# Projection as one channel-major product, with the residual and sums taken on VectorE

**Trace summary.** How to read it: one execution, slowest core, us unless ns; L and a number is a source line. 1 busy time by engine, 2 the same in 40 slices (tenths; PEclk the granted TensorE clock), 3 DMA queues, 4 the chain that set the end, 5 groups by cost and what they waited for, 6 DMA issues and landing times.

```text
span 1585.6 us, 55156 instructions
## 1 busy us (share of the span) xinstructions
PE 1489.0 (94%) x22810; PEld 1075.1 (68%) x22810; DVE 1131.8 (71%) x1857; ACT 1199.5 (76%) x2016; POOL 1015.5 (64%) x829
## 2 busy tenths in 40 slices
PE   5699999999999999999989999999999999999886
PEld 2377777776677777777566777777667777777555
DVE  4578888876667888876755888887666777777435
ACT  0488899896478888988457898899547988988334
POOL 1278888883138888886106888888313888888200
PEclk8699999998999999999998999999899999999899
DMA  9023222214552223311663322221455112211265
GB/s 239 13 52 92 76 76 75 53 44 89 128 176 69 76 72 93 87 45 35 128 174 95 85 75 76 76 53 43 96 123 164 44 41 52 64 29 35 47 131 172
DMA packets 95218, 134.57 MB, mean 85 GB/s; under 512 B 18808, under 2 KB 68184, under 8 KB 94168
## 3 DMA queue, kind: packets, MB, share of 16 engines
q1 hardware_dynamic: 87656, 126.85, 31.2%
q10 hardware_dynamic: 7408, 5.61, 1.5%
HBM read 78.02 MB, written 27.70 MB: 67 GB/s over the span
## 4 chain that ended last, share of the span: by engine, by line
PE 63%; POOL 10%; ACT 7%; issue 7%; DVE 5%; ACTq 3%; DMA 3%; SPq 2%; POOLq 0%; DVEq 0%
PE ps_t L1075 8%; PE ps_s L1062 7%; PE ps_qk L1045 6%; PE ps_o L1088 6%; PE ps_vy L1096 5%; PE ps_vy L1095 5%; PE ps_qk L1041 5%; PE ps_vy L1051 5%; POOL area L386 5%; PE ps_t L1246 4%; PE ps_qk L1246 2%; ACTq L673 2%; DVE area L811 2%; PE ps_t L1102 2%; PE ps_o L1246 2%
## 5 line engine op out<-in xcount | busy, mean ns | idle before, releaser
L386 POOL TENSOR_TENSOR area<-area,mx 128x768 f32<-128x768 f32 x256 | 376.9, 1472 | 318.0 <-DVE mx L816 316.6
L391 POOL TENSOR_TENSOR area<-area,rc 128x768 f32<-128x768 f32 x256 | 376.7, 1472 | 75.4 <-DVE rc L824 75.4
L811 DVE TENSOR_TENSOR area<-ps_s,bias 128x768 f32<-128x768 f32 x256 | 245.2, 958 | 234.9 <-PE ps_s L1062 233.6
L511 ACT ACTIVATE area<-area 128x768 f32<-128x768 f32 x256 | 214.9, 839 | 80.1 <-POOL area L386 78.0
L816 DVE TENSOR_REDUCE mx<-area 128x12 f32<-128x768 f32 x256 | 244.0, 953 | 8.9
L820 DVE TENSOR_REDUCE sm<-area 128x12 f32<-128x768 f32 x256 | 241.4, 943 | 4.7 <-ACT area L511 4.5
L1075 PE MATMUL ps_t<-idn,area 128*128 128x128 f32 x1536 | 226.6, 284 | 8.9 <-issue 5.4
L515 ACT ACTIVATE area<-ps_t 128x768 f32<-128x768 f32 x256 | 203.8, 796 | 7.5 <-PE ps_t L1075 7.4
L1095 PEld LDWEIGHTS ps_vy<-wp,area 96*128 96x128 f32 x1024 | 165.9, 193 | 63.6 <-issue 62.8
L1088 PEld LDWEIGHTS ps_o<-area,v 128*32 128x32 f32 x6144 | 125.8, 110 | 121.0 <-issue 74.6
L1096 PE MATMUL ps_vy<-dg,xn 96*128 96x96 f32 x1024 | 199.4, 277 | 0.0
(11 more groups left out here) (149 smaller groups left out, 2063.7 us busy)
## 6 DMA issues: line engine op xcount, KB each, us to landing
x<-x SPq DMA_DIRECT2D x64, 408.0 KB, 5.3
out<-x SPq DMA_DIRECT2D x60, 384.0 KB, 4.8
slab<-in_x SPq DMA_DIRECT2D x32, 576.0 KB, 7.0
chunk<-in_x SPq DMA_DIRECT2D x96, 192.0 KB, 2.4
area<-toep SPq DMA_DIRECT2D x96, 128.0 KB, 3.4
slab<-toep SPq DMA_DIRECT2D x80, 128.0 KB, 3.3
slab<-in_x SPq DMA_DIRECT2D x32, 192.0 KB, 6.2
x<-in_x SPq DMA_DIRECT2D x4, 768.0 KB, 16.7
```

The lines of the kernel that those rows point to most:

```text
L386: nc.gpsimd.tensor_tensor(s[i % 4], s[i % 4], mx[i % 4][:].unsqueeze(2).broadcast_to([P, GH, N]), ALU.subtract).then_inc(s_sub, 1)
L391: nc.gpsimd.tensor_tensor(s[i % 4], s[i % 4], rc[i % 4][:].unsqueeze(2).broadcast_to([P, GH, N]), ALU.mult).then_inc(s_p, 1)
L811: tt(s[i % 4].rearrange("p (e j a) k -> p e j (a k)", e=2, a=2), ps_s[:, :, 0:2 * P].rearrange("p j (e n) -> p e j n", e=2), term, ALU.add ...
```

**Timings so far.**

| | before |
|---|---|
| measured, median of three | 1589.11 us |
| profiled execution, its own time | 1587.53 us |
| its span | 1585.6 us |
| busy PE / DVE / ACT / POOL | 1489.0 / 1131.8 / 1199.5 / 1015.5 us |
| mean granted TensorE clock | 0.966 |

**Reference program.**

```python
# x is (4, 96, 128, 128); gn: GroupNorm with 32 groups, no affine part
def window_attention(x):             # windows of 8x8, shifted by 4, 6 heads of 16
    xs = roll(x, (-4, -4)); xw = windows(xs)              # (windows, 64, 96)
    q, k, v = split(xw @ qkv_w.T + qkv_b)
    attn = softmax(q * 16**-0.5 @ k.T + rpb + mask)
    return roll(unwindow(attn @ v @ proj_w.T + proj_b), (4, 4))
def dynamic_conv(x):                 # 7x7, depthwise, one filter per sample
    y = relu(bn(mean(x, (2, 3)) @ w1.T))
    return depthwise(x, y @ w2.T + b2) + bias
x = x + window_attention(gn(x))
x = x + dynamic_conv(gn(x))
```

**Patch.** The projection becomes one product of 512 columns with channels on the partitions, `wp` with a 97th row for the constant and `ot` with a row of ones. VectorE then computes `xn * (1/scale) + y` into `ycm` while it sums over the free axis (`accum_out`), ScalarE squares `ycm` into nothing with a sum of its own, and TensorE transposes `ycm` in four pieces into `ps_vy`, from which VectorE copies to `x1`. The normalisation of units moves from ScalarE to GpSimd, whose running sums go away, and the moment products of TensorE too: they become one reduction of `yst`. The order of work in a unit changes on all engines, the padding of rows stands earlier on ScalarE, and in the output stage the first projection of the next sample uses another bank.

```diff
...
+            def normalise(b, r, q, k):
+
+                pool.wait_ge(s_slab[q], 32 * (ROWS // 2 * b + r + 1))
+                wait_past(pool, s_pass, UNITS * b + KU * (2 * r + q) + k)
+                nc.gpsimd.tensor_tensor(passed[:], ones[:, 0:1], ones[:, 0:1], ALU.subtract).then_inc(s_pass, 1)
+                pairs = UP if k < KU - 1 else UP - 1
+                c0 = 4 * WS * k + SS
+                dst = xn[k].rearrange("c (i y w) -> c i y w", i=UP, w=WS)
+                scaled = lambda o, i: nc.gpsimd.tensor_scalar(o, i, gst[:, 5:6], gst[:, 6:7], ALU.mult, ALU.add)
+                src = slab[q][:, :, c0:c0 + WS * pairs].rearrange("c y (i w) -> c i y w", w=WS)
+                last = scaled(dst[:, 0:pairs, :, :], src)
                 if k == KU - 1:
-                    pool.wait_ge(s_acc, SUMS * b + (KU + 1) * r + KU)
-                    nc.gpsimd.tensor_tensor(acc[:, 0, :, 0:1], acc[:, 0, :, 0:1], view(slice(None), slice(0, 1)), ALU.add)
-                    nc.gpsimd.tensor_tensor(acc[:, 1, :, 0:1], acc[:, 1, :, 0:1], sq0.unsqueeze(2), ALU.add).then_inc(s_acc, 1)
-
-            def row(b, r, last, k0=0):
+                    scaled(dst[:, pairs, :, 0:SS], slab[q][:, :, W - SS:W])
+                    last = scaled(dst[:, pairs, :, SS:WS], slab[q][:, :, 0:SS])
+                last.then_inc(s_xn, 1)
+
+            def row(b, r, q, rr, last, k0=0):
                 for k in range(k0, KU):
+                    ua = UNITS * b + KU * r + k
                     for h in range(2):
                         i = 2 * k + h
-                        n = WG * b + 2 * KU * r + i
+                        n = 2 * ua + h
                         left = 2 * KU - 1 - i if last else AHEAD
-                        if left >= AHEAD:
+                        if h == 1 and left >= AHEAD:
                             sub_max(i + AHEAD, n + AHEAD)
+                        if not last and isinstance(r, int) and r == ROWS - 1 and i == 2:
+                            pool.wait_ge(s_gnok, b + 2)
+                        if h == 0 and not (last and k >= 1):
+
+                            if not (isinstance(ua, int) and ua == 0):
+                                pool.wait_ge(s_yc, ua)
+                            normalise(b, rr if k < 1 or q == 0 else rr + 1, q if k < 1 else 1 - q, (k + 3) % KU)
                         if left >= AHEAD - 1:
                             mult(i + AHEAD - 1, n + AHEAD - 1)
-                        if k0 == 2 and i == 4:
-                            sums(b, 0, 0)
-                        if h == 1 and not (isinstance(r, int) and (r, k) == (0, 0)):
-                            sums(b, r if k > 0 else r - 1, (k - 1) % KU)
+                        if h == 0 and left >= AHEAD:
+                            sub_max(i + AHEAD, n + AHEAD)
...
             def square(b, r, k):
 
                 ua = UNITS * b + KU * r + k
-                act.wait_ge(s_y, ua + 1)
-
-                wait_past(act, s_acc, SUMS * b + (KU + 1) * r + k)
-                view = row_of(r)
-                c0 = UP * k + 1
-                last = nc.scalar.activation(sq, view(slice(None), slice(c0, c0 + UP)), ACT.Square)
-                if k == KU - 1:
-                    last = nc.scalar.activation(sq0.unsqueeze(2), view(slice(None), slice(0, 1)), ACT.Square)
-                last.then_inc(s_sqr, 1)
-
-            def row(b, r, q, rr, last, k0=0, gn=False):
+                act.wait_ge(s_yc, ua + 1)
+                nc.scalar.activation(junk, ycm, ACT.Square, accum_out=sum_at(1, r, k)).then_inc(s_sqr, 1)
...
+            def row(b, r, last, k0=0, gn=False):
 
                 for k in range(k0, KU):
                     ua = UNITS * b + KU * r + k
                     for h in range(2):
                         i = 2 * k + h
                         n = 2 * ua + h
+                        start = isinstance(ua, int) and ua == 0
                         resume = k0 == 2 and i == 4
-                        start = isinstance(r, int) and (r, k) == (0, 0)
+                        if h == 0 and not start and not resume:
+                            evac_ot(ua - 1, (k - 1) % 2)
                         if resume:
-                            wait_past(act, s_ymm, ua - 1)
-                            normalise(b, 0, 1, 0)
-                        if h == 0 and not resume:
-                            if not start:
-                                evac_ot(ua - 1, (k - 1) % 2)
+                            evac_q(ua + 2, 0, ps_s[:, 1, :])
+                        evac_pt(n)
                         if not (last and i + AHEAD - 1 >= 2 * KU):
                             exp(i + AHEAD - 1, n + AHEAD - 1)
-                        evac_pt(n)
                         if h == 0:
-                            if resume:
-                                evac_q(ua + 2, 0)
+                            if not start:
+                                square(b, r if k > 0 else r - 1, (k - 1) % KU)
                             if not (last and k >= 2):
                                 evac_k(ua + 2, k % 2)
-                            if not (last and k >= 1):
-
-                                wait_past(act, s_ymm, ua)
-                                normalise(b, rr if k < 1 or q == 0 else rr + 1, q if k < 1 else 1 - q, (k + 3) % KU)
-                            if resume:
-                                square(b, 0, 0)
                         else:
                             if gn and k == 3:
                                 gn_sqrt(b + 1)
+                            if not (last and k >= 1):
+                                evac_q(ua + 3, (k + 1) % 2)
                             if not (last and k == KU - 1):
                                 evac_v(ua + 1, (k + 1) % 2)
...
+            def finish_y(b, r, k, bank=ps_qk):
+
+                dve.wait_ge(s_ymm, UNITS * b + KU * r + k + 1)
+                stt(ycm, xn[k], gst[:, 15:16], bank[0:C, :], ALU.mult, ALU.add,
+                    accum_out=sum_at(0, r, k)).then_inc(s_yc, 1)
+
             def evac_y(b, r, k):
 
-                ua = UNITS * b + KU * r + k
-                dve.wait_ge(s_ymm, ua + 1)
+                dve.wait_ge(s_yt, UNITS * b + KU * r + k + 1)
                 view = row_of(r)
                 c0 = UP * k + 1
                 src = ps_vy[:, 0:UP * C].rearrange("p (i c) -> p c i", c=C)
                 pairs = UP if k < KU - 1 else UP - 1
-                last = tt(view(slice(None), slice(c0, c0 + pairs)), src[:, :, 0:pairs],
-                          yrow[:, 0, :].unsqueeze(2).broadcast_to([P, C, pairs]), ALU.add)
+                last = nc.vector.tensor_copy(view(slice(None), slice(c0, c0 + pairs)), src[:, :, 0:pairs])
                 if k == KU - 1:
                     for i, at in enumerate((0, BX)):
-                        last = stt(view(slice(None), slice(at, at + 1)), src[:, :, pairs:UP], tokm[:, i:i + 1],
-                                   yrow[:, 1 + i, :].unsqueeze(2), ALU.mult, ALU.add)
+                        last = ts(view(slice(None), slice(at, at + 1)), src[:, :, pairs:UP], tokm[:, i:i + 1], None, ALU.mult)
                 last.then_inc(s_y, 1)
...
+                        start = isinstance(ua, int) and ua == 0
+                        ahead = i + AHEAD
+                        edge = ahead % (2 * KU) == 2 * KU - 1
+                        bottom = isinstance(r, int) and r + ahead // (2 * KU) == ROWS - 1
                         if k0 == 2 and i == 4:
                             wait_past(dve, s_out[0], 32 * b)
                             evac_y(b, 0, 0)
+                        if h == 0:
+                            if not start:
+                                if k0 == 2 and i == 4:
+                                    dve.wait_ge(s_sqr, UNITS * b + 1)
+                                finish_y(b, r if k > 0 else r - 1, (k - 1) % KU)
+                            if left >= AHEAD - 1:
+                                row_sum(i + AHEAD - 1, n + AHEAD - 1)
+                                invert(i + AHEAD - 1, n + AHEAD - 1)
                         if left >= AHEAD:
-                            ahead = i + AHEAD
-                            edge = ahead % (2 * KU) == 2 * KU - 1
-                            bottom = isinstance(r, int) and r + ahead // (2 * KU) == ROWS - 1
                             add_bias(ahead, n + AHEAD, edge, int(bottom))
-                            row_max(ahead, n + AHEAD)
                         if stats and six and i == 6:
                             gn_variance(b + 1, gn_link[0])
+                        if h == 0 and not start:
+                            if isinstance(r, int) and (r, k) == (1, 1):
+                                for j in range(1, BY // 2):
+                                    wait_past(dve, s_out[j], 32 * b)
+                            evac_y(b, r if k > 0 else r - 1, (k - 1) % KU)
+                        if left >= AHEAD:
+                            row_max(ahead, n + AHEAD)
```

(131 more changed lines are left out.)

186 lines of the change are left out of this document (77 added, 109 removed).

**Estimate beforehand.** TensorE set the old pace; the prediction took a 9.66 us loop of one unit over four engines to bound attention. 1589 + 88 - 20 + 2 gave about 1659, shaded to 1655 us, range 1575 to 1700.

**Outcome.** Slower: a run takes 9.8% more time than it did.

The changed kernel took 1747.45 us (median of four, 1743.63 to 1751.81) against 1588.8 us before (median of four): a ratio of 1.0983, 95% interval 1.0954 to 1.1012. It is slower by 158.7 us; the forecast was 1655, range 1575 to 1700. The profiled execution took 1743.63 us, its span is 1741.7 us, at a mean clock of 0.95.

A forecast was written before the change was run, and what follows sets the result against it.

The forecast's parts named there:

- a loop of one unit over four engines: In attention: with the projection ahead of the scores, VectorE, GpSimd and ScalarE work must finish before the next projection; 9.66 us.
- attention was to cost 88 us: Attention: 0.76 us more a unit, over about 116 of the 128 units, adds 88 us.
- TensorE saves about 0.3 us a unit, and it is lost: Attention: one 512-column product (1.03 us) and four transposes (0.5) replace 1.85 us of projection; the loop eats the saving.
- The chain takes 9.66 us, 0.76 above the old unit: Attention: links from projection through finish_y, maximum, subtraction and exp to evac_ot sum to 9.66 us, against 8.90 before.
- the prediction's way to 1535 us: Attention: looser loop, TensorE keeps its pace and saved 0.3 us a unit: 1589 - 35 - 20, about 1535; faster 0.17.
- GpSimd gets no new bound: GpSimd in attention: trades sums (1.03 and 1.0 us) for a normalise of 1.2 to 1.7 us and a small wait.
- Four transitions give back 20 us: Attention to convolution: sums per unit make the moment products (some 4 us) needless; 5 us off each of four transitions.
- The wait for the row of ones costs 2 us: At the kernel's start: waiting for the ones row adds 2 us.

**Why the prediction was wrong.**

It forecast 1655 us within 1575 to 1700; measured were 1747.45. The direction and the main mechanism, a loop of one unit over four engines that is longer than TensorE's work, were right. Three terms of the sum failed: attention was to cost 88 us and cost 131.4, the four transitions from attention to convolution were to give back 20 and cost 15.3, and the start was to cost 2 and cost 14.0, of which one wait is 9 to 11.

**Main cause: the new order closes chains over all four computing engines, one unit long, and they are longer than TensorE's own work.** The projection was moved ahead of the scores, right behind the eviction of the attention output (evac_ot). VectorE's queue runs its follow-up, finish_y (it adds the residual and sums), and the row sum before the bias add and maximum that GpSimd's subtraction and ScalarE's exp need, and exp stands ahead of the evictions that the next projection needs. A unit went from 8.88 to 9.97 us (median), attention from 1065.9 to 1197.3 us: +131.4 of the +156.1 us of span. With all the work kept and only the order changed back in part (keys ahead of the transposes, bias add and maximum ahead of the row sum, subtraction ahead of the multiplication) the kernel took 1651.77 us, 95.7 less. So 95.7 of the 158.7 us are order alone; attention fell to 1116.5 us. The other 63 us were not taken apart. A unit still took 9.33 us in that kernel, and TensorE still waited 8.6 of 200 us ahead of the projection for the attention output; whether a better order or only less work on the chain (finish_y and the four transposes are new on the chains) would bring the old pace back is not shown.

The Trainium skill, page "PSUM — Partial Sum Buffer", section "Engine vs sequencer instructions", says that the queues of ScalarE, VectorE and GpSimd are strictly first in, first out. The trace agrees: the queries ended at 211.16 us, yet their eviction started at 212.24, as it stood behind an exp that waited 1.40 us for GpSimd.

**TensorE saves about 0.3 us a unit, and it is lost: right, the saving is even larger.** Its busy time fell from 1489.0 to 1428.9 us. Start to start the projection takes 1.00 us and the four transposes 0.38, 1.38 in place of 1.85.

**The chain takes 9.66 us, 0.76 above the old unit: right in its links, short in its length.** Its terms add up to 9.65. Start to start, in a unit of the trace from 194.35 to 204.32 us, the links take 1.21 (projection), 0.67 (finish_y), 0.98 (row sum), 0.15 (reciprocal), 0.83 (bias add), 0.46 (copy to `x1`), 1.02 (maximum), 1.51 (subtraction), 0.75 (exp), 0.66 (eviction of the queries), 0.99 (of the values) and 0.74 (of the attention output, up to the next projection): 9.97. The 0.3 us missing were mostly hand-overs between engines (projection 1.21 for 1.05, maximum 1.02 for 0.95, the last eviction 0.74 for 0.64). The fourth unit of a row takes 10.31: the copy to `x1` comes in three pieces there and takes 0.81 up to the maximum in place of 0.46. Once in each of the first three samples there is a stall besides, an interval of 14 to 16 us; in the first, TensorE waits 2.47 us for the group variance, and right behind it, from 360.2 to 363.5 us, the granted clock was 0.50. Over 118 intervals all this made 131.4 us; 88 were forecast.

**A second chain was not seen.** The keys now stand behind the projection, finish_y and the four transposes, and the second scores of a unit need them evicted: TensorE waited 0.87 us there in a unit. Taking this wait away by reading old keys gave nothing (1752.76 us). Leaving out GpSimd's subtraction for every second group, which shortens the first chain, gave 45.5 us (1701.91). Both together gave 107.8 (1639.66). Each chain nearly hides the other: with the first one shortened a unit still took 9.70 us, TensorE waiting 17.6 of 200 us for the keys. So a first chain as loose as in the prediction's way to 1535 us would not have been enough for that time; the second had to be loose too.

**GpSimd gets no new bound: right.** With its norm and the wait ahead of it left out the kernel took 1745.11 us, a unit of 9.97 us. The norm was estimated at 1.2 to 1.7 us, with no row beside it, and took 0.77 in one piece, 1.40 in the three pieces of a row's last block.

**Four transitions give back 20 us: wrong, they cost 15.3.** Counted was that the moment products go; they did, and the moments came 6.2 us earlier in the first transition. Left out of the count was the rest of the path, which goes on through TensorE and ScalarE: from the moments to the finished filter it took 16.1 us against 10.7, and from there to the convolution 19.3 against 10.3. By the trace other work was put ahead of it: VectorE waits 5.80 us for the hidden layer, whose product stands behind keys, a product with v and queries. Only the last sample, with no next one to prepare, gained (28.1 to 22.0 us). From 420 to 428 us the granted clock was 0.50, that is 1.2 GHz, and a product of 512 columns took 1.91 to 1.99 us in place of 1.03. TensorE was busy for 4.89 of the 8 us before that. The clock fell before the change too (0.61 from 371 to 379 us), and there TensorE had been busy for 8.00 of 8 us. It stayed low longer after the change: 0.50 again from 432 to 441 us, where the kernel before had 0.88 from 379 to 393. How much of the 15.3 us this makes is not shown.

The Trainium skill, "TensorE: Matmul & The Clock Gate", section "What's actually happening", says that the throttled level is the default and that activity releases it; the trace agrees in the way up: TensorE was busy without a gap in its filler products from 441.5 to 450 us, and the clock was 0.50 up to 445.5 and 1.00 from 446.

That ScalarE issues half the first taps (the filter matrices of the convolution) late was tried and is not the cause: with SyncE issuing all of them the three stretches took 39.4, 37.9 and 36.4 us against 39.2, 37.8 and 37.9. Which of the pieces of work put ahead costs most was not tried.

**The wait for the row of ones costs 2 us: it costs 9 to 11.** The wait stands ahead of the first queries and ends only when VectorE has done all its set-up and two fills, where TensorE had idled 9.61 us. With the wait moved to the first unit, and all first taps issued by SyncE, the kernel took 1738.8 us, and the first eviction of the attention output started at 83.0 us in place of 94.0 (92.4 and 92.7 in two other runs with the same set-up). The remaining few us of the start's 14.0 stay open.

**What to carry to other kernels.**

Before an operation is moved to the front of an engine's queue, write down for one period what each of its consumers does before it gets to feed the same point again, and add up the links from start to start, with the hand-overs; if the sum is above the busiest engine's work, as here, the saving on that engine is lost. When two such chains are close, the gains of loosening them do not add up (here +5.3 and -45.5 us alone, -107.8 together), and the largest idle time of an engine may be worth nothing: loosen both in one run before a chain is acquitted. And follow a serial stretch to its end: here it started 6.2 us sooner, and other work ahead of it on the engines further down took that back and more.

**What the runs showed of the hardware.**

GpSimd's one-input TENSOR_SCALAR of 96x512 took 0.77 us, where its two-input TENSOR_TENSOR of 128x384 took 1.03 us before: less time for a longer row in each partition. A sum taken on the side cost little to read out: VectorE's finish_y took 0.74 us plus 0.08 to read the accumulator, and ScalarE's square 0.63 plus 0.19; no run has either operation without its sum. Two fills of one partition each (1x512) took VectorE 1.03 us in all.
